# Small-head attention: order of the output projection, place of the turned maxima, and two heads per cell of the value sums

**Profile.** How to read it: one execution, slowest core, us unless ns; L and a number is a source line. 1 busy time by engine, 2 the same in 40 slices (tenths; PEclk the granted TensorE clock), 3 DMA queues, 4 the chain that set the end, 5 groups by cost and what they waited for, 6 DMA issues and landing times. The chain is left out here.

```text
span 7144.7 us, 188221 instructions
## 1 busy us (share of the span) xinstructions
PE 5952.3 (83%) x79612; PEld 4324.0 (61%) x79612; DVE 4756.6 (67%) x16855; ACT 2861.5 (40%) x4942; POOL 1026.5 (14%) x922
## 2 busy tenths in 40 slices
PE   4454559898898788888889889999999999999997
PEld 3343446666666477777767656666666666666665
DVE  6777975545547866666644477677686776776864
ACT  2221224444442521111111155566556555565563
POOL 1213531212110100000000011201110111011101
PEclk7666779999988955555599999999999999999998
DMA  1000000000000000000000000000000000000000
GB/s 35 1 0 3 1 31 1 1 1 1 1 1 5 5 3 3 3 3 3 3 24 1 10 11 2 7 6 2 11 2 2 11 2 7 6 2 7 2 2 15
DMA packets 59221, 43.50 MB, mean 6 GB/s; under 512 B 21577, under 2 KB 54157, under 8 KB 58259
## 3 DMA queue, kind: packets, MB, share of 16 engines
q1 hardware_dynamic: 49849, 26.26, 1.4%
q10 hardware_dynamic: 8538, 5.27, 0.3%
HBM read 29.42 MB, written 2.10 MB: 4 GB/s over the span
## 5 line engine op out<-in xcount | busy, mean ns | idle before, releaser
L276 DVE TENSOR_REDUCE peak<-ps 128x8 f32<-128x1024 f32 (+1 forms) x832 | 817.0, 1024 | 235.5 <-PE ps L191 234.8
L320 ACT ACTIVATE e<-ps,H_lowT_s 128x1024 f32<-128x1024 f32 x384 | 406.7, 1110 | 212.4 <-PE ps L215 212.4
L320 ACT ACTIVATE e<-ps,H_lowT_c 77x1024 f32<-77x1024 f32 x384 | 405.1, 1104 | 202.0 <-PE ps L215 202.0
L229 PEld LDWEIGHTS ps<-e,H_vt 128*32 128x32 f32 (+1 forms) x12288 | 313.3, 110 | 245.1 <-ACT e L320 130.7
L2485 POOL TENSOR_TENSOR H_rstd<-H_veps,neghalf 128x4 f32<-128x4 f32 (+1 forms) x148 | 161.9, 1094 | 1965.5 <-DVE H_veps L2481 1965.5
L229 PE MATMUL ps<-e,H_vt 128*32 128x128 f32 (+1 forms) x12288 | 423.5, 277 | 18.0 <-DVE xs L296 13.1
L215 PE MATMUL ps<-H_qr,H_km 32*128 32x128 f32 (+1 forms) x12288 | 418.9, 271 | 0.0
L215 PEld LDWEIGHTS ps<-H_qr,H_km 32*128 32x128 f32 (+1 forms) x12288 | 396.8, 166 | 13.7 <-issue 0.3
L191 PE MATMUL ps<-H_km,H_qr 32*128 32x512 f32 (+1 forms) x3072 | 392.2, 532 | 0.0
L2176 ACT ACTIVATE F_rz<-F_gsum 128x32 f32<-128x32 f32 x256 | 58.6, 229 | 822.6 <-DVE F_gsum L2121 822.6
L328 ACT ACTIVATE oT<-ps 128x512 f32<-128x512 f32 x416 | 248.4, 597 | 299.4 <-PE ps L229 293.1
(11 more groups left out here) (633 smaller groups left out, 13850.9 us busy)
## 6 DMA issues: line engine op xcount, KB each, us to landing
H_f<-in_L_xcond_f_w SPq DMA_DIRECT2D x12, 256.0 KB
H_nw<-in_L_xcond_n_w SPq DMA_DIRECT2D x18, 128.0 KB, 2.2
A_cond<-in_cond ACTq DMA_DIRECT2D x1, 2048.0 KB, 11.6
G_w<-in_L_ffn_w SPq DMA_DIRECT2D x8, 256.0 KB
G_w<-in_L_ffn_w ACTq DMA_DIRECT2D x8, 256.0 KB, 8.0
out_x<-x_all SPq DMA_DIRECT2D x1, 2048.0 KB, 8.7
ctx_rows<-in_ctx SPq DMA_DIRECT2D x1, 1232.0 KB
D_wq<-in_L_xcond_attn_wq SPq DMA_DIRECT2D x2, 512.0 KB
```

The source lines that it names most:

```text
L229: last = nc.tensor.matmul(ps[PAD_COLS * s:PAD_COLS * (s + 1), FLAT, r * S:(r + 1) * S], vt_of(u)[0:keys, QUAD * r + s, :], e[0:keys, half, ...
L276: last = nc.vector.tensor_reduce(peak[:, HL * half:HL * (half + 1)], view, AX.X, ALU.max, negate=True)
L320: nc.scalar.activation(e[0:keys, half, :], ps[0:keys, AGAIN[half]:AGAIN[half] + 2, :].rearrange("p b t -> p (b t)"), ACT.Exp, bias=low(u) ...
```

**Starting point.**

- time, median of 3 runs: 7143.05 us (7141.23 to 7145.55)
- the profiled execution's own time: 7146.52 us
- its span: 7144.7 us
- PE (matmul) busy: 5952.3 us, 83%
- PEld (weight load) busy: 4324.0 us, 61%
- DVE (VectorE) busy: 4756.6 us, 67%
- ACT (ScalarE) busy: 2861.5 us, 40%
- POOL (GpSimd) busy: 1026.5 us, 14%

**Task.**

```python
def _attn(q, k, v, mask):                      # HD = 8, H = 16
    scores = jnp.einsum('bqhd,bkhd->bhqk', q, k) / np.float32(np.sqrt(HD))
    scores = jnp.where(mask[:, None, None, :], jnp.float32(-jnp.inf), scores)
    w = jax.nn.softmax(scores, axis=-1)
    return jnp.einsum('bhqk,bkhd->bqhd', w, v)
...
for i in range(NL):                            # NL = 6 layers
    ...
    a = _attn(q, k, v, src_mask).reshape(B, L, D) @ so_w[i].T
    x = x + a
    ...                                        # q, k, v anew; 77 keys
    a = _attn(q, k, v, ctx_mask).reshape(B, L, D) @ co_w[i].T
    x = x + a
    ...                                        # feed-forward
```

**Change tried.**

`outputs` is called inside `scores` of the next unit, between the laying of the mask in banks 2 and 3 and the wait for the exponential, where it stood between `values` and `again`. The maxima are turned into columns 256 to 383 of the bank that holds the value sums (`FLAT`), and the waits of `area_free` fall away. In `values` the two heads of a cell of 32 columns are accumulated, each over values that are zero in the other head's half, so that the sums fill 256 columns where they filled 512; `flatten` copies 256 columns, `flip` has two transposes where it had four. On VectorE `spread_peaks` comes ahead of `norm`. On GpSimd the copy of the values into their padded layout is made in two pieces.

```diff
-        AREA = slice(256, 512)
+        AREA, TURNED = slice(256, 512), slice(256, 384)
...
-            def scores(u):
+            def scores(u, between=None):
                 N = first + u
                 ready(u)
                 if N >= 1:
                     pe.wait_ge(sem["peaks_ready"], N)
                 if low_of:
                     lay_low(u, (2, 3))
+                if between:
+                    between(u - 1)
                 if N >= 2:
                     pe.wait_ge(sem["exp_done"], 2 * N - 3)
...
             def turn_peaks(u):
                 pe.wait_ge(sem["peaks_ready"], first + u + 1)
-                if area_free:
-                    area_free(u)
-                nc.tensor.matmul(ps[:, PEAKS, 0:S], peak_parts[:], ident_b[:], start=True, stop=True).then_inc(sem["peaks_turned"], 1)
+                nc.tensor.matmul(ps[:, FLAT, TURNED], peak_parts[:], ident_b[:], start=True, stop=True).then_inc(sem["peaks_turned"], 1)
...
                 pe.wait_ge(sem["exp_done"], 2 * N + half + 1)
-                if half == 0 and N >= 1:
-                    pe.wait_ge(sem["o_normed"], N)
-                for c in range(2):
-                    r = 2 * half + c
-                    for s in range(QUAD):
-                        last = nc.tensor.matmul(ps[PAD_COLS * s:PAD_COLS * (s + 1), FLAT, r * S:(r + 1) * S], vt_of(u)[0:keys, QUAD * r + s, :],
-                                                e[0:keys, half, (QUAD * c + s) * S:(QUAD * c + s + 1) * S], start=True, stop=True,
-                                                skip_group_check=True)
+                if half == 0:
+                    pe.wait_ge(sem["shift_ready"], min(N + 2, first + units))
+                    if N >= 1:
+                        pe.wait_ge(sem["o_normed"], N)
+                for x in range(2):
+                    for c in range(QUAD):
+                        i = 2 * c + x
+                        last = nc.tensor.matmul(ps[PAD_COLS * c:PAD_COLS * (c + 1), FLAT, half * S:(half + 1) * S], vt_of(u)[0:keys, HL * half + i, :],
+                                                e[0:keys, half, i * S:(i + 1) * S], start=(x == 0), stop=(x == 1), skip_group_check=True)
                 last.then_inc(sem["pv_done"], 1)
...
-                for r in range(QUAD):
-                    last = nc.tensor.transpose(ps[:, FLAT, r * S:(r + 1) * S], oT[:, r * S:(r + 1) * S], ident[:, :])
+                for half in range(2):
+                    last = nc.tensor.transpose(ps[:, FLAT, half * S:(half + 1) * S], oT[:, half * S:(half + 1) * S], ident[:, :])
                 last.then_inc(sem["o_flipped"], 1)
...
             for u in range(units):
+                if u >= 2:
+                    flip(u - 2)
                 turn_peaks(u)
                 if u + 1 < units:
-                    scores(u + 1)
+                    scores(u + 1, meanwhile)
+                elif meanwhile:
+                    meanwhile(u)
                 if u:
                     values(u - 1, 0)
                     values(u - 1, 1)
-                if meanwhile:
-                    pe.wait_ge(sem["shift_ready"], first + u + 1)
-                    meanwhile(u)
+                elif filled:
+                    filled(1)
                 again(u)
-                if u:
-                    flip(u - 1)
+            flip(units - 2)
...
                 if meanwhile:
                     meanwhile(u)
+                spread_peaks(u)
                 if u >= 2:
                     norm(u - 2)
-                spread_peaks(u)
...
-                nc.scalar.activation(oT[:], ps[:, FLAT, :], ACT.Copy).then_inc(sem["o_read"], 1)
+                nc.scalar.activation(oT[:, 0:2 * S], ps[:, FLAT, 0:2 * S], ACT.Copy).then_inc(sem["o_read"], 1)
...
-                            nc.gpsimd.tensor_copy(vt[0:n, g % 2, :, :, 0:HD],
-                                                  values_all[0:n, group(g), :].rearrange("p u (h d) -> p u h d", d=HD)).then_inc(sem["spread"], 1)
+                            for x in range(2):
+                                last = nc.gpsimd.tensor_copy(in_cell(vt[0:n, g % 2], x)[:, :, :, 0:HD],
+                                                             values_all[0:n, group(g), :].rearrange("p u (m x d) -> p u m x d", x=2, d=HD)[:, :, :, x, :])
+                            last.then_inc(sem["spread"], 1)
```

More of the change, by code:

```diff
@@ L164, in keep_clock, with small_tensor @@
                                  ones_b[:].unsqueeze(1).broadcast_to([128, 2, S]), start=True, stop=True, skip_group_check=True)
-        def small_tensor(pe, first, units, keys, q_of, km_of, vt_of, low_of, ready, ready_values, meanwhile=None, area_free=None,
-                         filled=None, tail=None):
+        def small_tensor(pe, first, units, keys, q_of, km_of, vt_of, low_of, ready, ready_values, meanwhile=None, filled=None, tail=None):
             rows = lambda r: slice(ROWS * r, ROWS * (r + 1))
@@ L241, in small_tensor @@
             if filled:
-                filled()
+                filled(0)
             else:
@@ L288, in spread_peaks @@
                 dve.wait_ge(sem["peaks_turned"], first + u + 1)
-                nc.vector.tensor_tensor(shift[:], ps[:, PEAKS, 0:S].unsqueeze(1).broadcast_to([128, QUAD, S]),
+                nc.vector.tensor_tensor(shift[:], ps[:, FLAT, TURNED].unsqueeze(1).broadcast_to([128, QUAD, S]),
                                         own_row[:].unsqueeze(2).broadcast_to([128, QUAD, S]), ALU.mult).then_inc(sem["shift_ready"], 1)
@@ L293, in norm @@
                 dve.wait_ge(sem["o_flipped"], first + u + 1)
-                p = ps[:, FLAT, :].rearrange("p (h d) -> p h d", d=PAD_COLS)
+                p = ps[:, FLAT, 0:2 * S].rearrange("p (h d) -> p h d", d=PAD_COLS // 2)
                 step(nc.vector.reciprocal(den[:], p[:, :, HD]))
@@ L341, in small_scalar, with in_cell @@
                 meanwhile(units, 0)
+        def in_cell(t, x):
+            return t.rearrange("p u (m x) (c y) -> p u m x c y", x=2, c=2)[:, :, :, x, x, :]
         def bias_rows(step, wide, src):
@@ L1587, in _ @@
                         step(nc.gpsimd.memset(vt[:], 0.0))
-                        nc.gpsimd.memset(vt[:, :, :, :, HD:HP], 1.0)
+                        for b in range(2):
+                            for x in range(2):
+                                nc.gpsimd.memset(in_cell(vt[:, b], x)[:, :, :, HD:HP], 1.0)
                         pool.wait_ge(sem["var_ready"], 1)
@@ L1811, in _ @@
                                 pool.wait_ge(sem["pv_done"], 2 * U * (g - 1))
-                            nc.gpsimd.tensor_copy(vt[:, g % 2, :, :, 0:HD],
-                                                  vr[:, g * U:(g + 1) * U, :].rearrange("p u (h d) -> p u h d", d=HD)).then_inc(sem["spread"], 1)
+                            for x in range(2):
+                                last = nc.gpsimd.tensor_copy(in_cell(vt[:, g % 2], x)[:, :, :, 0:HD],
+                                                             vr[:, g * U:(g + 1) * U, :].rearrange("p u (m x d) -> p u m x d", x=2, d=HD)[:, :, :, x, :])
+                            last.then_inc(sem["spread"], 1)
                 rest()
@@ L2660, in pieces @@
                             def pieces(u):
-                                if u == 0:
-                                    pe.wait_ge(sem["v_read"], NG * (attention(r) + 1))
-                                elif u == B:
+                                if u == B:
                                     outputs(r, PAIRS - 2, 0, m)
@@ L2669, in during @@
                             return pieces
[L2671 to L2678, removed]
                         def attend(r, keys, low, m):
@@ L2692, in ready, with filled @@
                                     pe.wait_ge(sem["v_read"], NG * (a + 1) - 2)
-                            def filled():
+                            def filled(part):
+                                if part == 1:
+                                    pe.wait_ge(sem["v_read"], NG * (a + 1))
+                                    return
                                 for g in (NG - 2, NG - 1):
@@ L2713, in attend @@
                                          lambda u: vt[:, (u // U) % 2, u % U], lambda u: low[:, u * keys:(u + 1) * keys],
-                                         ready, ready_values, during(r, m), area_free(r), filled, tail)
+                                         ready, ready_values, during(r, m), filled, tail)
                         conditions(0)
```

**Effect.** The edit saved 0.59% of the run time.

The changed kernel took 7107.18 us, the median of ten runs (7068.26 to 7177.95), against 7144.5 us before (ten runs, 7141.23 to 7150.13). The ratio is 0.9941 with a 95% interval of 0.9916 to 0.9967; it leaves out the longest of the ten runs, 7177.95 us, which counts as a slow one. The spread itself is new: 110 us, where the kernel before has 9. It goes with TensorE's clock: averaged over a whole run, the granted clock is between 0.850 (the shortest run) and 0.834 (the longest) of full speed in these ten, where thirteen runs of the kernel before that were made for the experiments lie between 0.854 and 0.856. The forecast was 7059 us with a range to 7105. The profiled execution took 7113.69 us, its span is 7111.9 us.

What follows compares the result with a forecast made beforehand. The prediction took a chain through TensorE, ScalarE and VectorE to bound each unit. Gains of 71 us in cross-attention and 13 in self-attention, none in block E, summed to 84 us: 7059 us, range 7015 to 7105.

Steps and rivals of the forecast that it cites:

- the copies on ScalarE and GpSimd: Shorter copies on ScalarE and two copies on GpSimd, claimed to lie off the chain; no time counted for them.
- The chain through the exponential, the scores and the maxima in cross-attention: Cross-attention units: chain alone needs 4.23 us; 0.85 us gained per pair of units, 84 pairs, 71 us.
- the possible 1.16: Cross-attention, two units: 9.62 us against 8.46 for the chain alone; 0.85 of the possible 1.16 us counted as gained.
- Self-attention: the term: Self-attention: odd unit exceeds the chain by about 0.3 us; 0.15 counted a pair, 84 pairs, 13 us.
- The attention of block E: Block E has no pieces of the projection to move: no gain counted.
- The way to slower that was named: Both attentions: pieces outlast the exponential, delaying `scores` 0.4 us a pair, no gain behind `values`: 7210 us; chance of slower 0.08.

**Why the prediction was wrong.**

**The cause of the measured time.** Moving the output projection ahead of the wait for the exponential, with two transposes fewer where the sums are turned back, shortens each of the six cross-attentions from 146.8 to 149.9 us to about 132.8 us. In the profiled run two of the six lost their TensorE clock at the start, stayed at 1.2 GHz for some 100 and 65 us, and gave back 70.2 us. The other runs show the loss in their mean granted clock: 0.834 to 0.850 in all ten runs of the changed kernel, 0.854 to 0.856 in thirteen of the kernel before. With TensorE's idle time at the start of each cross-attention filled with products of constants, the clock stayed at 2.4 GHz in all six and the kernel took 7038.43 us, 103 us less than before (ratio 0.9851, 0.9835 to 0.9868); the same kind of filling in the kernel before gave at most 6 us. So the change without that loss is worth nearly 100 us, and the measured 37 us (7144.5 to 7107.18) are what the clock left of it.

**The step that failed: no term for the clock.** The prediction summed times at full clock, put the copies on ScalarE and GpSimd off the chain, and never asked whether the thin start of a cross-attention (TensorE waits there for the first queries, maxima and exponential), where the clock of the kernel before already falls to 0.50 for some 4 us, would be as harmless with less work on TensorE. It wasn't. The kernel held a hint: at the start of each self-attention it already puts six products of constants (`keep_clock`), at that of a cross-attention none. How long the clock stays down goes with the two transposes taken out per unit: with each transpose made twice again, and all else as changed, no fall at the start of a cross-attention lasted over 7 us and four runs lay within 14 us (7076.72 to 7090.82); with two transposes and the projection back at its old place, two of six cross-attentions lost the clock for some 31 us each and the kernel took 7176.96 us. What the chip counts, so that two transposes more bring the clock back, no run here shows, nor whether other work would do the same, nor why only some of the cross-attentions are hit. The Trainium skill, "TensorE: Matmul & The Clock Gate", section "What's actually happening", says that activity of the array releases its throttle. The trace agrees that the clock falls after thin use (TensorE busy 1.56 of 2 us, then a mean clock of 0.63); it does not bear out that a TensorE which the profile calls busy gets its clock back: at 0.50 it was busy 39.0 of 39 us, from 4440 to 4479 us.

**The chain through the exponential, the scores and the maxima in cross-attention: right, and its gain counted too low.** The prediction held that in a unit `again` (the second scores), the first half of the exponential, the next unit's scores and the first half of their maxima follow one another, and that work of TensorE between the value sums and `again` delays this chain. It gave the chain 4.23 us a unit as a floor; a unit takes 4.31, since TensorE is done with the value sums 0.1 us after the maxima. It counted 0.85 us gained in each two units, 71 us in all; two units went from 9.62 to 8.62 us, and with the starts filled in both kernels, so at full clock on both sides, the six cross-attentions went from 880.9 to 797.5 us, 83 us less. Fearing that the value sums and the division (`norm`), put behind the spread of the maxima, would come close behind the chain, it took 0.31 us off the possible 1.16; 0.16 us were lost. With the projection at its old place a cross-attention took 146.2 us at full clock, so the move is what gains; of the 14 us a stage, the shorter turning back adds 3.7 once the projection is moved (with each transpose made twice a stage took 136.4 us for 132.7), since the products then end with the exponential.

**Self-attention: the term was mis-sized.** The prediction counted 0.15 us per two units, 13 us. Of two units one carries the projection's products, the other its transposes. The unit with products did fall from 5.42 us to some 5.3, but the one with transposes rose from 5.10 to 5.15 (`again` at 5203.15 and 5208.25 us before, 5206.96 and 5212.11 after). A stage without a fall of the clock went from 162.3 to 161.0 us, 8 us for six; in the profiled runs, falls included, the six gave 3.0 us (978.7 to 975.7). The maxima of 128 keys are the later end there (TensorE waits 0.33 us for them), and products that end 0.2 us behind the exponential delay the chain. The attention of block E, put at nothing, was 2.7 us shorter, in part by the clock (a mean of 0.98 before, 1.00 after).

**The range and the way to slower.** The time lies 2 us above the range's upper end, 7105: it had room for the size of the gain, none for a time that differs from run to run by 110 us. That the median came so near is luck, since a gain larger than forecast and an unforeseen loss met there. The way to slower that was named, pieces of the projection that reach past the exponential in both attentions, was not the one that acted: in cross-attention the mask laid after the exponential came 1.26 us after `again` with either piece, as before (1.25).

**What to carry to other kernels.**

Taking work off TensorE can cost its clock, as it did here: where a stage begins thinly and the granted clock dips there before the change, look at what in the loop brings it back before removing it. A few products of constants in the idle time of such a start can cost next to nothing and be worth more than the change itself seemed to be: here they took the changed kernel from 7107.18 to 7038.43 us, 69 us, where the change had shown 37. A spread between runs that was not there before is a sign to look at the granted clock by stage before arguing about terms.

**What was not expected of the hardware.**

TensorE stayed at 1.2 GHz for some 100 us (4379 to 4479 us) in a loop that the profile shows as 99 to 100% busy, and then held 2.4 GHz in the same loop to the end of the stage with 18.57 of 19 us busy. With two transposes of 128x128 more per unit no such fall lasted over 7 us in the one execution profiled.
